# u*B of the 32 odd tiles made by TensorE as turned u times a diagonal of B

## The edit

All 32 odd tiles are now in `MADE`. For these TensorE makes v in `bv` by itself: u is turned (transposed) once for each quarter of the pass and copied to SBUF by ScalarE, B of the odd states is turned once for each direction, and v is, for each of 8 chunks of 128 positions, turned u times a 128x128 diagonal matrix of B. The diagonals of tiles 1, 5, 9, ... are made by ScalarE as eight scaled copies of the identity, those of tiles 3, 7, 11, ... by GpSimd in one affine select. The scan of every tile then reads dA from the tile's own buffer and v from `bv`. VectorE's multiplications fall from 50 to 32 in a pass; GpSimd's products with B and their loads from memory are gone. The u and delta of direction 1 are laid out in one buffer of three halves, to make room.

```diff
-    SHARED = (7, 11, 15, 19, 23, 27, 31, 35, 39, 43, 47, 55, 59, 63)
-    B_AHEAD, V_AHEAD = 5, 5
+    MADE_BY_ACT = tuple(range(1, TILES, 4))
+    MADE_BY_POOL = tuple(range(3, TILES, 4))
+    MADE = tuple(sorted(MADE_BY_ACT + MADE_BY_POOL))
+    A_AHEAD, V_AHEAD = 1, 5
+    SEED_V = 2
...
+    TURN_B_AT = (38, 4)
+    TURN_U_AT = (54, 5, 27, 42)
+    W_AT, RAW_AT = 55, -6
...
-            def load_b(it, k, s):
-                d, n, i = QUARTER_DIR[k // NS], k % NS, SHARED.index(k)
-                sp.wait_ge(h_ready, tiles(it, max((SHARED[i - NV] + 1) if i >= NV else (SHARED[i - NV] + 1 - TILES), -SEED)))
-                sp.dma_start(v_sb[i % NV][:], c_rows[s, d, n:n + 1, :].to_broadcast([P, T])).then_inc(vb_loaded[i % NV], 16)
...
-            def times_b(it, k, s):
-                c, d = k // HALF_TILES, QUARTER_DIR[k // NS]
-                if k == SHARED[0]:
-                    pool.wait_ge(u_ready, it * 2 + 1)
-                if k == next(t for t in SHARED if t >= NS):
-                    pool.wait_ge(u_ready, it * 2 + 2)
-                i = SHARED.index(k)
-                v = v_sb[i % NV][:]
-                pool.wait_ge(vb_loaded[i % NV], it * (16 * len(SHARED) // NV) + 16 * (i // NV + 1))
-                nc.gpsimd.tensor_tensor(v, u_of(d, s)[:, c, :], v, ALU.mult).then_inc(vp_ready, 1)
+            def before_diagonals(it, k):
+                pool.wait_ge(bt_out, it * DIRS + (2 - QUARTER_DIR[k // NS]))
+                pool.wait_ge(v_made, last_use(MADE_BY_POOL, it, k))
+
+            def diagonals(it, k, s):
+                d, n = QUARTER_DIR[k // NS], k % NS
+                nc.gpsimd.affine_select(out=dg_pool[:].rearrange("p (q t) -> p q t", q=CHUNKS),
+                                        in_=bt_of(d, s)[:, :, n // 2:n // 2 + 1].to_broadcast([P, CHUNKS, P]),
+                                        compare_op=ALU.is_equal, fill=0.0, base=0, pattern=[[0, CHUNKS], [-1, P]],
+                                        channel_multiplier=1).then_inc(diag_by_pool, 1)
...
+                    if k + V_AHEAD in MADE_BY_POOL:
+                        before_diagonals(it, k + V_AHEAD)
+                    if more and k + V_AHEAD - TILES in MADE_BY_POOL:
+                        before_diagonals(it + 1, k + V_AHEAD - TILES)
                     product(it, k, s)
...
-                if k in SHARED:
-                    act.wait_ge(h_ready, tiles(it, k - 1))
-                    to = bv[k % 2]
-                else:
-                    act.wait_ge(summed, tiles(it, k + 1 - gap(k)))
-                    to = tile_of(k)
-                nc.scalar.activation(to[:], delta_of(d, s)[:, c, :], ACT.Exp,
+                act.wait_ge(summed, tiles(it, k + 1 - gap(k)))
+                nc.scalar.activation(tile_of(k)[:], delta_of(d, s, c), ACT.Exp,
                                      scale=a_step[s][:, c, n:n + 1]).then_inc(da_ready, 1)
 
-            def both_signs(e, h, i, j, to, bias, done):
-                nc.scalar.activation(scratch[j][:, e, half(h)], bank[i % 2][:], ACT.Abs, bias=bias).then_inc(abs_done, 1)
-                nc.scalar.activation(to[:, e, half(h)], bank[i % 2][:], ACT.Relu, bias=bias).then_inc(done, 1)
+            def diagonals(it, k, s):
+
+                d, n = QUARTER_DIR[k // NS], k % NS
+                act.wait_ge(bt_out, it * DIRS + (2 - d))
+                act.wait_ge(v_made, last_use(MADE_BY_ACT, it, k))
+                for q in range(CHUNKS):
+                    made_one = nc.scalar.activation(dg_act[:, chunk(q)], ident[:], ACT.Copy,
+                                                    scale=bt_of(d, s)[:, q, n // 2:n // 2 + 1])
+                made_one.then_inc(diag_by_act, 1)
+
+            def copy_turned_u(it, quarter):
+                act.wait_ge(u_turned, turns(it, quarter))
+                nc.scalar.copy(ut[quarter % 2][:], banks[:]).then_inc(ut_out, 1)
+
+            def copy_turned_b(it, d, s):
+                act.wait_ge(b_turned, it * DIRS + (2 - d))
+                nc.scalar.copy(bt_of(d, s)[:],
+                               bank[0][:, 0:CHUNKS * NS // 2].rearrange("p (q n) -> p q n", q=CHUNKS)
+                               ).then_inc(bt_out, 1)
...
                     tile_exp(it, k, s)
+                    if k + A_AHEAD in MADE_BY_ACT:
+                        diagonals(it, k + A_AHEAD, s)
+                    if k - AHEAD == TURN_B_AT[1]:
+                        copy_turned_b(it, 0, s)
+                    if k - AHEAD in TURN_U_AT[1:]:
+                        copy_turned_u(it, TURN_U_AT.index(k - AHEAD))
...
+            def make_v(it, k, s):
+                if k == next(t for t in MADE if t // NS == k // NS):
+                    pe.wait_ge(ut_out, turns(it, k // NS))
+                if k in MADE_BY_ACT:
+                    pe.wait_ge(diag_by_act, count_of(MADE_BY_ACT, it, k + 1))
+                    diag = dg_act
+                else:
+                    pe.wait_ge(diag_by_pool, count_of(MADE_BY_POOL, it, k + 1))
+                    diag = dg_pool
+
+                pe.wait_ge(h_ready, tiles(it, k - 1))
+                for q in range(CHUNKS):
+                    mm = pe.matmul(bv[k % 2][:, chunk(q)], ut[k // NS % 2][:, chunk(q)], diag[:, chunk(q)],
+                                   start=True, stop=True)
+                mm.then_inc(v_made, 1)
+
+            def turn_u(it, quarter, s):
+                d = QUARTER_DIR[quarter]
+                pe.wait_ge(u_ready, it * 2 + (2 - d))
+                for q in range(CHUNKS):
+                    mm = pe.transpose(banks[:, chunk(q)], u_of(d, s, quarter // 2)[:, chunk(q)], ident[:])
+                mm.then_inc(u_turned, 1)
+
+            def turn_b(it, d):
+                for q in range(CHUNKS):
+                    mm = pe.matmul(bank[0][:, q * NS // 2:(q + 1) * NS // 2], dbc[:, chunk(q)], ident[:, 1:NS:2],
+                                   start=True, stop=True)
+                mm.then_inc(b_turned, 1)
...
-                    if (k + 2) % TILES in SHARED:
-                        pass
-                    elif k + 2 < TILES:
-                        rep_b(it, k + 2, s)
+                    to_bv = make_v if (k + 2) % TILES in MADE else rep_b
+                    if k + 2 < TILES:
+                        to_bv(it, k + 2, s)
                     elif more:
-                        rep_b(it + 1, k + 2 - TILES, 1 - s)
+                        to_bv(it + 1, k + 2 - TILES, 1 - s)
...
+                    if k == TURN_B_AT[1]:
+                        pe.wait_ge(ut_out, turns(it, 0))
+                        if more:
+                            pe.wait_ge(logvar, (it + 1) * NH + 1)
+                        turn_b(it, 0)
+                    if k == TURN_U_AT[1]:
+                        pe.wait_ge(bt_out, it * DIRS + 2)
+                        if more:
+                            pe.wait_ge(logvar, (it + 1) * NH + NH)
+                        turn_u(it, 1, s)
+                    if k == TURN_U_AT[2]:
+                        if not early(it, 1):
+                            pe.wait_ge(gated, it * DT)
+                        if more:
+                            pe.wait_ge(conv_out, (it + 1) * (2 * FILLS) + 2 * FILLS)
+                        turn_u(it, 2, s)
+                    if k == TURN_U_AT[3]:
+                        pe.wait_ge(gated, it * DT + 1)
+                        turn_u(it, 3, s)
...
-                if k in SHARED:
-                    dve.wait_ge(summed, tiles(it, k + 1 - gap(k)))
-                    dve.wait_ge(vp_ready, others(it, k + 1))
-                    a, b = bv[k % 2][:], v_sb[SHARED.index(k) % NV][:]
+                if k in MADE:
+                    dve.wait_ge(v_made, made(it, k + 1))
                 else:
                     dve.wait_ge(v_ready, own(it, k + 1))
-                    a, b = h, bv[k % 2][:]
+                a, b = h, bv[k % 2][:]
...
-                    if k + 1 not in SHARED:
+                    if k + 1 not in MADE:
```

More of the change, by code:

```diff
@@ L104, in conv_seq_kernel @@
         parts0 = sb("parts0", [P, T], BF16)
-        delta1 = [sb(f"delta1_{s}", [P, DT, T]) for s in range(2)]
-        u1 = [sb(f"u1_{s}", [P, DT, T]) for s in range(2)]
+        delta1 = sb("delta1", [P, DT + 1, T])
+        u1 = sb("u1", [P, DT + 1, T])
         parts1 = [sb(f"parts1_{s}", [P, T], BF16) for s in range(2)]
@@ L111, in conv_seq_kernel, with place, delta_of, u_of @@
         dbc = sb("dbc", [P, T])
[L113 to L117, removed]
+        def place(d, s, c):
+            return (1 if c == 0 else 2 * s) if d else c
+        def delta_of(d, s, c):
+            return (delta1 if d else delta0)[:, place(d, s, c), :]
+        def u_of(d, s, c):
+            return (u1 if d else u0)[:, place(d, s, c), :]
+        def both_halves(pair, d, s):
+            return pair[:, s:s + DT, :] if d else pair[:]
+        def swapped(d, s):
+            return d == 1 and s == 0
         def parts_of(d, s):
@@ L129, in conv_seq_kernel, with bt_of @@
```

(107 more changed lines are left out.)

10 lines of the change are left out of this document (5 added, 5 removed).

## The computation

```python
def _ssm(x, dbc_w, dtp_w, dtp_b, A_log, Dp):
    A = -jnp.exp(A_log)                                  # (256, 16)
    dbc = jnp.einsum('bld,ed->ble', x, dbc_w)
    delta, Bm, Cm = jnp.split(dbc, [32, 48], axis=-1)
    delta = softplus(jnp.einsum('blr,dr->bld', delta, dtp_w) + dtp_b)
    dA = jnp.exp(delta[..., None] * A)
    dBu = delta[..., None] * Bm[:, :, None, :] * x[..., None]
    h = dA_t * h + dBu_t                                 # scan over the 1024 positions
    y = jnp.einsum('bdn,bn->bd', h, C_t)
    return y + x * Dp

def _block(x, p):
    xn = layernorm(x) * ln_g + ln_b
    xp = xn @ proj_w.T + proj_b
    z = silu(xp)
    x1 = _ssm(softplus(xp @ convf_w.T + convf_b), ...)
    x2 = _ssm(softplus(reversed(xp) @ convb_w.T + convb_b), ...) reversed
    return x1 * z + x2 * z + x
```

## Where the time went without the edit

| | before |
|---|---|
| time, median of 3 | 19956.15 us (19954.33 to 19957.06) |
| profiled execution: time, span | 19934.59 us, 19932.9 us |
| granted TensorE clock, mean | 0.916 |
| DVE busy | 19455.5 us (98%) |
| POOL busy | 19157.3 us (96%) |
| PE busy | 14528.1 us (73%), weight loads 9891.2 us (50%) |
| ACT busy | 11945.0 us (60%) |
| DMA | mean 231 GB/s |
| 10080 to 10096 us (projections, convolutions) | PE busy 15.89 of 16 us, ACT 8.47, clock 0.93 |
| 10096 to 10112 us | PE busy 14.95, ACT 14.40, clock 1.00 |
| 10112 to 10128 us | PE busy 11.91, ACT 13.29, clock 1.00 |
| 10032 to 10048 us | PE busy 11.68, ACT 6.50, clock 0.71 |

### One profiled run, no edit

How to read it: one execution, slowest core, us unless ns; L and a number is a source line. 1 busy time by engine, 2 the same in 40 slices (tenths; PEclk the granted TensorE clock), 3 DMA queues, 4 the chain that set the end, 5 groups by cost and what they waited for, 6 DMA issues and landing times.

```text
span 19932.9 us, 254164 instructions
## 1 busy us (share of the span) xinstructions
PE 14528.1 (73%) x76704; PEld 9891.2 (50%) x76704; DVE 19455.5 (98%) x11328; ACT 11945.0 (60%) x12793; POOL 19157.3 (96%) x8468
## 2 busy tenths in 40 slices
PE   7777777777777777777777777777777777777776
PEld 4454544445554454554545444445545454455454
DVE  7999999999999999999999999999999999999999
ACT  6565655656556565665656656565565656656564
POOL 7999999999999999999999999999999999999999
PEclk8999999999899899999999999999998999999998
DMA  6777777777777777777777777777777777777776
GB/s 213 229 235 228 232 233 228 234 229 236 227 230 236 225 235 233 226 235 230 236 228 234 233 225 236 228 233 232 228 236 224 235 234 228 234 229 235 230 235 215
DMA packets 1241817, 4594.63 MB, mean 231 GB/s; under 512 B 164480, under 2 KB 175232, under 8 KB 1191040
## 3 DMA queue, kind: packets, MB, share of 16 engines
q1 hardware_dynamic: 1106560, 4035.41, 59.3%
q0 software_dynamic: 82944, 503.35, 12.6%
q10 hardware_dynamic: 50688, 36.88, 0.7%
HBM read 4046.61 MB, written 134.22 MB: 210 GB/s over the span
## 4 chain that ended last, share of the span: by engine, by line
issue 46%; DVE 31%; PE 15%; ACT 5%; DVEq 1%; POOL 1%; ACTq 1%; DMA 0%; POOLq 0%
DVE tile L934 17%; DVE bv L918 11%; PE y L756 6%; PE bank L789 5%; PE bv L746 4%; ACT tile L562 2%; DVE w L949 1%; ACT pre L570 1%; ACT bv L562 1%; POOL tile L394 1%; ACT xf L567 1%; DVE z L941 1%; DVE yt L941 1%; PE bank L777 0%; DVEq L917 0%
## 5 line engine op out<-in xcount | busy, mean ns | idle before, releaser
L394 POOL TENSOR_TENSOR tile<-tile,c 128x1024 f32<-128x1024 f32 x6144 | 14669.4, 2486 | 670.1 <-DVE tile L934 572.4
L934 DVE TENSOR_TENSOR_SCAN tile<-tile,bv 128x1024 f32<-128x1024 f32 x4800 | 10775.0, 2275 | 138.7
L756 PEld LDWEIGHTS y<-ident,tile 128*128 128x128 f32 x49152 | 6530.2, 156 | 1125.5 <-issue 359.5
L756 PE MATMUL y<-ident,tile 128*128 128x128 f32 x49152 | 7068.6, 298 | 5.6 <-POOL tile L394 5.6
L746 PE MATMUL bv<-parts,select 128*128 128x512 bf16 x9600 | 3320.4, 432 | 5107.4 <-DVE tile L934 5092.9
L918 DVE TENSOR_TENSOR bv<-u,bv 128x1024 f32<-128x1024 f32 x4800 | 5720.0, 1214 | 118.9 <-PE bv L746 102.9
L562 ACT ACTIVATE tile<-delta,a_step 128x1024 f32<-128x1024 f32 x4800 | 5339.6, 1141 | 129.9 <-PE y L756 115.9
L746 PEld LDWEIGHTS bv<-parts,select 128*128 128x128 bf16 x9600 | 687.2, 104 | 7045.1 <-DVE tile L934 6808.2
L562 ACT ACTIVATE bv<-delta,a_step 128x1024 f32<-128x1024 f32 x1344 | 1504.4, 1119 | 3526.9 <-DVE tile L934 3354.2
L406 POOL TENSOR_TENSOR v<-u,v 128x1024 f32<-128x1024 f32 x1344 | 3347.3, 2491 | 0.0
L934 DVE TENSOR_TENSOR_SCAN tile<-bv,v 128x1024 f32<-128x1024 f32 x1344 | 3044.2, 2265 | 108.9 <-ACT bv L562 104.7
(11 more groups left out here) (74 smaller groups left out, 10264.3 us busy)
## 6 DMA issues: line engine op xcount, KB each, us to landing
c<-c_rows SPq DMA_DIRECT2D x6144, 512.0 KB, 4.7
v<-c_rows SPq DMA_DIRECT2D x1344, 512.0 KB, 5.9
w<-pre POOLq DMA_DIRECT2D x96, 1024.0 KB, 11.0
xf<-tmp POOLq DMA_DIRECT2D x96, 1024.0 KB, 11.8
delta<-pre POOLq DMA_DIRECT2D x96, 1024.0 KB, 10.7
delta<-tmp POOLq DMA_DIRECT2D x96, 1024.0 KB, 10.8
pre<-out_dram SPq DMA_DIRECT2D x88, 1024.0 KB, 6.8
out_dram<-z POOLq DMA_DIRECT2D x96, 512.0 KB, 9.1
```

What stands on the lines that cost most here:

```text
L394: nc.gpsimd.tensor_tensor(tile_of(k)[:], tile_of(k)[:], c_sb[k % NC][:], ALU.mult).then_inc(p_ready, 1)
L756: mm = pe.matmul(y[:, chunk(q)], tile_of(k)[:, chunk(q)], ident[:], is_transpose=True, start=(k % HALF_TILES == 0 and q % (CHUNKS // NH) = ...
L934: nc.vector.tensor_tensor_scan(h, a, b, 0.0, ALU.mult, ALU.add).then_inc(h_ready, 1)
```

## Measured

The kernel now needs 3.8% more time.

The kernel takes 20722.33 us (20716.3 to 20731.5, 4 runs) against 19955.24 us before: a ratio of 1.0385, 95% interval 1.0372 to 1.0398. It is 3.9% slower; 19400 was forecast. The profiled execution has a span of 20724.1 us at a mean granted TensorE clock of 0.969.

What follows compares the result with a forecast made beforehand. VectorE bounds the old pass. Afterwards about ten slot pairs set by TensorE at 6.5 to 8.3 us and the others by VectorE at 5.8 give about 200 us, plus 2 for ScalarE: 202 us, 19400 us, between 18700 and 20300.

Steps and rivals of the forecast that it cites:

- What bounds the kernel: VectorE bounds the old pass, 202.7 of 207.9 us, GpSimd close at 199.6; afterwards TensorE sets some convolution and projection slots.
- The price of a made tile: On TensorE, eight fp32 matmuls cost 1.78 us a made tile, 57 us for 32 tiles.
- about ten of the 32 pairs of tiles set by TensorE: About ten pairs of slots take TensorE's 6.5 to 8.3 us, the others VectorE's 5.8, giving about 200 us.
- GpSimd: Loses 14 products (34.9 us), gains 16 selects of likely 1.0 to 1.2 us each; put at 184 us a pass.
- VectorE's saving: 18 of 50 multiplications removed at 1.19 us each, 21.4 us a pass, leaving 181.
- pairs at 5.8 us: Pairs of slots not set by TensorE are set by VectorE at 5.8 us.
- ScalarE: Gains 128 small activations, 43.6 us, and four copies; reaches 172 on average, full in the same slots, 2 us added.
- its other side: Clock stays at 0.916 and TensorE's and ScalarE's in-order queues stall one another: 213 us, 20450 us; slower had chance 0.26.

Runs made afterwards that it cites:

- half of the tiles made: Against the full change, only GpSimd's 16 diagonal tiles are made by TensorE; the other 16 odd tiles are multiplied on VectorE again; 20583.73 us, ratio 1.0326.
- v in one pass: Full change with factor B left out of the 32 made tiles: TensorE transposes u by the identity, 8 records instead of 16; 19691.24 us, ratio 0.9874.

## Review

### Why the prediction was wrong

The kernel became 3.9% slower because two things took back more than VectorE's 17.5 busy us a pass had given. The larger is TensorE's own time for v of the 32 made tiles: with half of the records of these tiles left out the kernel took 19691.24 us instead of 20722.33, 10.6 us a pass. The other is ScalarE's making of diagonals ahead of work that TensorE waits for: with one block of eight made in each it took 19986.87 us, 7.5 us a pass. With both left out it took 18750.01 us.

**What bounds the kernel: right.** VectorE and GpSimd were full before, and TensorE, with the convolutions of the next pass in its list, was the next limit. The prediction said that TensorE would set the pace there. It does: 15.95 of 16 us busy at full clock, with VectorE at 13.4. One reading behind it overstated how full TensorE was before: the stretch of the kernel before that it called full (15.89 of 16 us) began right after a wait of TensorE of 8.39 us, and its clock was 0.93. A stretch of the same kind of slots at full clock had 14.70 of 16 us busy (PE, PEld, DVE, ACT, POOL, clock, DMA share, GB/s):

```profile
10288.00:10304.00 16.00, 14.70 (x79) 9.56 (x80) 15.79 (x11) 9.85 (x13) 16.00 (x8) 1.00 0.67 239
```

**The price of a made tile: right.** Eight fp32 matmuls as sixteen records, 1.78 us forecast and 1.79 us measured. Cutting them to eight records, with every diagonal still made and awaited, gave 10.6 us a pass back (ratio 0.9874 instead of 1.0385). This is the main cause of the outcome. What was mis-sized is how long the slots then take. The prediction had about ten of the 32 pairs of tiles set by TensorE, 14.4 us above VectorE's pace in all. With ScalarE's diagonals cut short a pass inside a layer takes 206.1 us on average, 19.5 above the 186.6 that VectorE alone needs (32 pairs at 5.69 us, and 4.5 for its four other operations). Not all of the 19.5 need be TensorE's: ScalarE's other steps are still in it, and the first pass of a layer, which is some 10 us longer in both kernels.

**GpSimd: right.** A select was put at 1.0 to 1.2 us and took 1.149; GpSimd is busy 185.0 us a pass, forecast 184.

**VectorE's saving: too large.** Each removed multiplication was put at 1.19 us, which left 181 us of VectorE's work in a pass; it is 185.2. The trace of the kernel before shows why. A pair of tiles with two multiplications takes 6.62 us and one with a single multiplication 5.70 (VectorE before, from pair to pair):

```profile
9997.67 1.21 DVE L918 TENSOR_TENSOR bv<-u,bv 128x1024 f32<-128x1024 f32 x1
9998.98 2.29 DVE L934 TENSOR_TENSOR_SCAN tile<-tile,bv 128x1024 f32<-128x1024 f32 x1
10001.19 2.26 DVE L934 TENSOR_TENSOR_SCAN tile<-bv,v 128x1024 f32<-128x1024 f32 x1
10003.37 2.33 DVE L918 TENSOR_TENSOR bv<-u,bv 128x1024 f32<-128x1024 f32 x2
10005.61 4.46 DVE L934 TENSOR_TENSOR_SCAN tile<-tile,bv 128x1024 f32<-128x1024 f32 x2
10009.99 1.21 DVE L918 TENSOR_TENSOR bv<-u,bv 128x1024 f32<-128x1024 f32 x1
```

The two multiplications overlap each other (2.33 us for both), and a scan that follows its own multiplication starts 1.31 us after it, while the scan after two starts 2.24 us after the first. So the second one is worth 6.62 - 5.70 = 0.92 us, and 18 of them 16.6 us instead of 21.4. The time forecast was not taken from the 181 us but from pairs at 5.8 us, so this miss did not enter it. A pair takes 5.69 us, and 6.82 with one of VectorE's four other operations in it; that makes 32 x 5.69 + 4.5 = 186.6 us a pass, where 32 pairs at 5.8 us are 185.6. This part was low by 1 us only. The Trainium skill, "VectorE: DVE Perf Modes", section on the TRN2 errata, says that SBUF latency is exposed between instructions and gives (N+151)/0.96 ns for an fp32 add of two tensors, an estimate of 1224 ns at 1024 elements. The trace agrees for the duration of one multiplication, 1217 ns, but two in a row took 2.33 us and not twice that.

**ScalarE: the step that failed.** The prediction saw that it would gain 128 small activations and be full in the same slots, and allowed 2 us for it. It costs about 7.5: with one block of eight made in each of its diagonals the kernel took 19986.87 us instead of 20722.33. It is also lost elsewhere than was said: that cut gave nothing back in the convolution slots (tiles 16 to 31, 55.0 and 55.1 us), where the prediction had ScalarE full, and 7.2 us in tiles 32 to 47 (57.9 to 50.7). Two pairs of tiles there take 9.25 and 13.08 us (median) and fall to 5.99 and 9.31. ScalarE is not full on average (76%). It works its list in order, so 2.45 us of diagonal stand ahead of the softplus that frees a bank for TensorE, and 4.5 us of silu and tables ahead of a diagonal. Each such delay stops TensorE for 3 us. Behind the one at the turning of B, TensorE's next 32 records took 6.87 us instead of 3.60 at a lower granted clock, and VectorE stood for 6.2 us. The prediction named queues that stall one another as half of its other side (a pass of 213 us, 20450 us in all; a slower kernel had a chance of 0.26). The other half of that side, a clock that stays at 0.916, did not come: it rose to 0.969, as the forecast had it.

**The last pass of a layer: missed.** It costs about 12.5 us more than the others at 11 changes of layer, which the kernel before did not pay; that is some 140 of the 767 us lost. TensorE there waits for the load of the last weights, 256 KB issued by ScalarE. What differs is its order against a 1 MB accumulating transfer that GpSimd issues. After the change it comes behind it, and with both parts left out just ahead of it (first pair of rows after the change, second pair with both left out):

```profile
10195.62 0.87 POOL L453 DMA_DIRECT2D delta<-tmp  x1
...
10196.25 0.40 ACTq L538 DMA_DIRECT2D yt<-in_L_conv_convb_w_dram  x1
```

```profile
9233.01 0.40 ACTq L538 DMA_DIRECT2D yt<-in_L_conv_convb_w_dram  x1
...
9233.54 0.82 POOL L453 DMA_DIRECT2D delta<-tmp  x1
```

The first load landed after 11.64 us, about when the large transfer did (10.61 us after its own issue), the second after 3.46 us. It is so at all 11 changes of layer: 11.4 to 11.9 us behind the transfer (10.5 to 11.8 with half of the tiles made, 1.8 us behind it), 2.8 to 3.9 us half a us ahead of it, 6.7 to 13.3 us issued at the same moment (v in one pass), and 2.6 to 2.8 us in the kernel before, where the transfer is issued 5 us later. With both parts left out the extra time is gone (192.4 against 193.1 us). No run moves the load alone, so that the order is the cause is well supported and not shown.

**The sum.** Forecast were 202 us a pass and measured are 215.9. Of the 13.9 missing us about 5.5 are ScalarE's delays beyond the 2 us allowed, 5.1 the pairs set by TensorE and what else is in the 19.5 us (against 14.4), 1.0 VectorE's own pairs, and 1.4 the changes of layer (11 x 12.5 over 96). The 113 us before the first scan were not in the sum either, 1.2 us a pass. These make 14.2; they overlap a little. Only TensorE's and ScalarE's parts were shown by taking each away, the others are worked out from the rows.

### What to carry to other kernels

When work moves to an engine that is free on average, place it in the list of that engine slot by slot: TensorE was busy for 73% of the span, but after the change it was full in the convolution slots (15.95 of 16 us). Whether more than two buffers of `bv` would have let it work ahead was not tried. Count small operations on an in-order engine by what stands behind them, not by their busy time: 39 us of small activations on an engine at 76% cost 7.5 us a pass because steps that TensorE waited for stood behind them. Price a removed instruction by the distance between starts with and without it (0.92 us here), not by its duration (1.21). And look at the order of small loads and large transfers where the timing shifts: a load that landed after 2.7 us took 11.6 us in the changed kernel.

### What the runs showed of the hardware

A wait of 3.22 us on TensorE was followed by 32 records that took 6.87 us from start to start instead of 3.60, and the stall of VectorE behind it was 6.2 us, nearly twice the wait. An affine select of 1024 columns from a broadcast source took 1149 ns on GpSimd, while a multiplication of two tensors of that size took 2414. The turning of B writes only 8 columns a matmul, yet its sixteen records with 128x128 weights took 10275.45 - 10273.64 = 1.81 us in the kernel with half of the tiles made, as much as sixteen with 128 columns and weights of that size (1.79 us). Here fewer columns saved nothing. A 256 KB load issued 0.63 us behind a 1 MB accumulating transfer landed after 11.4 to 11.9 us, and one issued 0.5 us ahead of it after 2.8 to 3.9 us.
